# Seven rectangles of a rank comparison on GpSimd, their rows added up by ScalarE, and the diagonal mask in PSUM

**Trace summary.** How to read it: one execution, slowest core, us unless ns; L and a number is a source line. 1 busy time by engine, 2 the same in 40 slices (tenths; PEclk the granted TensorE clock), 3 DMA queues, 4 the chain that set the end, 5 groups by cost and what they waited for, 6 DMA issues and landing times.

```text
span 267.0 us, 3285 instructions; the slowest of 8 cores (262.5 to 267.0 us)
## 1 busy us (share of the span) xinstructions
PE 237.3 (89%) x989; PEld 87.7 (33%) x989; DVE 222.4 (83%) x318; ACT 130.1 (49%) x215; POOL 157.8 (59%) x84
## 2 busy tenths in 40 slices
PE   7969999989978999999999999999929994988790
PEld 3522233423222333333333343333312241333450
DVE  2750477398896989999999999999999997899994
ACT  1553603221792679448944794479401352131840
POOL 3000300016949998998999899989953791381101
PEclk9977999559998899999999999999976998699996
DMA  5995044400001442144314431443141000000002
GB/s 142 259 325 184 0 49 55 49 7 0 4 0 20 49 56 36 18 48 56 39 17 49 56 38 15 49 57 42 12 49 17 2 0 1 0 0 2 0 0 60
DMA packets 7832, 12.43 MB, mean 47 GB/s; under 512 B 2468, under 2 KB 2596, under 8 KB 7816
## 3 DMA queue, kind: packets, MB, share of 16 engines
q1 hardware_dynamic: 6992, 11.24, 25.5%
q10 hardware_dynamic: 824, 1.00, 1.4%
HBM read 6.07 MB, written 0.39 MB: 24 GB/s over the span
## 4 chain that ended last, share of the span: by engine, by line
PE 68%; DVE 12%; ACT 7%; DMA 5%; issue 5%; ACTq 1%; POOL 0%; DVEq 0%
PE psum L611 67%; DMA ssm_weights<-in_pack_ssm 5%; DVE states L1167 3%; ACT psum L482 2%; DVE states L1162 1%; DVE states L1041 1%; DVE stat L1131 1%; PE psum L645 1%; DVE x_sq L1136 0%; DVE gamma L1064 0%; DVE x_sq L1133 0%; DVE x_mid L1132 0%; DVE stat L1134 0%; DVE stat L1130 0%; ACT soft L452 0%
## 5 line engine op out<-in xcount | busy, mean ns | idle before, releaser
L482 ACT ACTIVATE psum<-psum,a_neg 128x512 f32<-128x512 f32 x96 | 60.3, 660 | 72.2 <-PE psum L611 71.9
L344 POOL TENSOR_TENSOR front<-states,c_all 128x1024 f32<-128x1024 f32 x23 | 53.9, 2359 | 45.9 <-DVE stat L1016 26.9
L611 PE MATMUL psum<-delta,pick 32*128 32x512 f32 x192 | 72.4, 665 | 0.0
L611 PE MATMUL psum<-du,pick 32*128 32x512 f32 x148 | 54.9, 695 | 10.2 <-DVE states L1041 8.9
L344 POOL TENSOR_TENSOR front<-gamma,c_all 128x1024 f32<-128x1024 f32 x24 | 56.4, 2362 | 7.5 <-DVE gamma L1064 4.8
L1041 DVE TENSOR_TENSOR states<-psum,b_all 128x1024 f32<-128x1024 f32 x37 | 44.7, 1209 | 8.0 <-PE psum L611 5.0
L1064 DVE TENSOR_TENSOR_SCAN states<-psum,states 128x512 f32<-128x512 f32 x38 | 45.5, 1246 | 0.6 <-ACT psum L482 0.5
L611 PEld LDWEIGHTS psum<-delta,pick 32*128 32x128 f32 x192 | 21.4, 189 | 32.7 <-issue 30.0
L611 PE MATMUL psum<-zeros 128*128 128x512 f32 x60 | 31.8, 633 | 0.0
L1064 DVE TENSOR_TENSOR_SCAN gamma<-psum,gamma,states 128x512 f32<-128x512 f32 x24 | 29.2, 1264 | 0.1
L611 PE MATMUL psum<-front,ssm_weights 128*32 128x512 f32 x192 | 28.8, 644 | 0.0
(11 more groups left out here) (134 smaller groups left out, 282.0 us busy)
## 6 DMA issues: line engine op xcount, KB each, us to landing
u_drive<-du SPq DMA_DIRECT2D x22, 256.0 KB
gamma<-in_gamma_t SPq DMA_DIRECT2D x8, 512.0 KB, 14.8
ssm_weights<-in_pack_ssm ACTq DMA_DIRECT2D x1, 708.0 KB, 13.4
front<-in_first SPq DMA_DIRECT2D x1, 504.0 KB, 5.0
ffn_weights<-in_pack_ffn SPq DMA_DIRECT2D x1, 360.0 KB, 13.2
out<-x_rms SPq DMA_DIRECT2D x1, 256.0 KB, 2.6
mix_weights<-in_pack_mix ACTq DMA_DIRECT2D x1, 128.5 KB, 9.2
resid<-in_txt ACTq DMA_DIRECT2D x1, 128.0 KB, 6.1
```

Source lines behind the costliest of these rows:

```text
L344: g_.tensor_tensor(y_part[:, J % 4, :, :], h[d][:, 2 * j:2 * j + 2, :], c_all[:, u % 2, :].rearrange("p (o t) -> p o t", o=1).to_broadcast ...
L482: a.activation(o[:, :], o[:, :], ACT.Exp, scale=a_neg[:, n:n + 1]).then_inc(decay_done, 1)
L611: return t_.matmul(o, lhsT, rhs, start=start, stop=stop, **kw)
```

**Starting point.**

| what | us |
|---|---|
| time, median of 3 runs (range) | 266.87 (266.24 to 269.95) |
| profiled execution, its own time | 268.76 |
| its span, slowest core (all cores 262.5 to 267.0) | 267.0 |
| busy: TensorE matmul / VectorE / GpSimd / ScalarE | 237.3 / 222.4 / 157.8 / 130.1 |
| last normalization, first and last start on VectorE | 243.97 to 248.38 |
| comparisons after it, first start to last end | 248.72 to 260.20 |
| first final step, end of the last addition | 260.24 to 263.37 |

**Reference program.**

```python
h = jnp.concatenate([tok(x), txt], axis=1)               # (8, 1536, 64)
h = h + attn(layernorm(h))                               # forward and backward scan
z = layernorm(h)
weights = (jnp.einsum('bsd,do->bso', z, wr) + br)[..., 0]
_, idx = jax.lax.top_k(weights, 768)
sel_idx = idx[:, :767]                                   # the top 767 of 1536
sel = take(z, sel_idx)
y = gelu(sel @ w1 + b1) @ w2 + b2
y = y * take(weights, sel_idx)
h = h + (zeros.at[sel_idx].set(y) + z)
```

**Patch.** Of the rectangles, five (tiles 6 to 10, with 640, 512, 384, 256 and 128 columns) and two (tiles 2 and 3 against tiles 4 to 11, 1024 columns each) go from VectorE to GpSimd, which writes 0 or 1 without a row sum. ScalarE copies each of them to a spare place with `accum_out`, which gives the row sum, at set places between the dense layers. GpSimd's three additions of inputs move behind the comparisons. The mask of the diagonal squares is copied by ScalarE into PSUM once, and VectorE reads it there; the transposed last chunk goes to another bank for that. TensorE's column sums are split in the same way.

```diff
-        PIECES = [*((j, j, NT) for j in (TC, TC + 1)), *((j, TC, NT) for j in range(TC)),
-                  *((j, j, NT) for j in range(TC + 2, NT)), *((j, j, TC) for j in range(TC))]
+        PIECES = [*((j, j, NT) for j in (TC, TC + 1)), *((j, TC, NT) for j in (0, 1)),
+                  *((j, j, j + 1) for j in range(TC + 2, NT)), *((j, j, TC) for j in range(TC))]
+        POOL_PIECES = [*((j, j + 1, NT) for j in range(TC + 2, NT - 1)), *((j, TC, NT) for j in (2, 3))]
+        MASK = SIDE[:, 0:P]
+        TURN3 = [SIDE, SIDE, LAST_OUT]
...
-            for m, c in enumerate(FINAL_ORDER):
+            def pool_compare(k):
+                j, lo, up = POOL_PIECES[k]
+                pool.wait_ge(scanned, 2 * NU * PAIRS)
+                pool.wait_ge(last_part, 1)
+                pool.wait_ge(state_added, TPC * NU)
+                pool.wait_ge(n3, N3_OPS * FINAL_ORDER.index(j // TC) + 14)
+                pool.wait_ge(row_copied, 2)
+                g_.tensor_scalar(higher[:, j, lo * P:up * P], w_row[:, lo * P:up * P], stat3[:, WT, j:j + 1], None,
+                                 ALU.is_le).then_inc(pool_compared, 1)
+            def add_inputs(m):
+                c = FINAL_ORDER[m]
                 pool.wait_ge(n3, N3_OPS * (m + 1))
                 g_.tensor_tensor(x_sum[:, tiles(c), :], resid[:, tiles(c), :], xl[:, tiles(c), :], ALU.add).then_inc(x_summed, 1)
+            for k in range(3):
+                pool_compare(k)
+            pool.wait_ge(n3, N3_OPS * NC)
+            for k in range(3, len(POOL_PIECES)):
+                pool_compare(k)
+            for m in range(NC):
+                add_inputs(m)
...
+            def sum_rows(k):
+                j, lo, up = POOL_PIECES[k]
+                act.wait_ge(pool_compared, k + 1)
+                act.wait_ge(gated, NU)
+                o = sum(P * (n - m) for _, m, n in POOL_PIECES[:k])
+                a.activation(spare[:, o:o + (up - lo) * P], higher[:, j, lo * P:up * P], ACT.Copy,
+                             accum_out=row_sum[:, 1, j:j + 1]).then_inc(rows_summed, 1)
+            act.wait_ge(xt_copied, 4)
+            act.wait_ge(ffn_in, 16)
+            a.activation(MASK, W["before"], ACT.Copy).then_inc(mask_copied, 1)
             root3(2)
             nc.scalar.preload_act_table_set("gelu_apprx_tanh_and_others")
             hidden(0)
             weight_row(2)
             turned(2)
+            for k in range(3):
+                sum_rows(k)
             hidden(1)
             ffn_out(0)
+            sum_rows(3)
             hidden(2)
             ffn_out(1)
+            sum_rows(4)
             ffn_out(2)
+            sum_rows(5)
+            sum_rows(6)
...
+            for k in range(3):
+                pool_ranks(k)
             ffn_out(0)
             ffn_out(1)
             hidden(2)
-            for k in range(2, 2 + TC):
+            for k in range(2, 4):
                 ranks(k)
             turn_out(0)
+            pool_ranks(3)
+            pool_ranks(4)
             ffn_out(2)
             turn_out(1)
-            for k in range(2 + TC, len(PIECES) - TC):
+            for k in range(4, len(PIECES) - TC):
                 ranks(k)
+            pool_ranks(5)
             turn_out(2)
+            pool_ranks(6)
...
-                    last = v.scalar_tensor_tensor(hi[:, j * P:(j + 1) * P], w_row[:, j * P:(j + 1) * P], w, W["before"],
+                    last = v.scalar_tensor_tensor(hi[:, j * P:(j + 1) * P], w_row[:, j * P:(j + 1) * P], w, MASK,
                                                   ALU.is_le, ALU.mult, accum_out=row_sum[:, 0, j:j + 1])
...
             dve.wait_ge(compared, len(PIECES))
+            dve.wait_ge(rows_summed, len(POOL_PIECES))
```

More of the change, by code:

```diff
@@ L206, in build @@
         compared, ranked = sem("compared"), sem("ranked")
+        pool_compared, rows_summed, mask_copied = sem("pool_compared"), sem("rows_summed"), sem("mask_copied")
         y_turned, final, out_ready, out_stored = sem("y_turned"), sem("final_step"), sem("out_ready"), sem("out_stored")
@@ L537, in turned @@
                     a.activation(xl_t[0:DM, cols(c)].rearrange("p (t o q) -> p t o q", o=2, q=P)[:, :, odd, :],
-                                 SIDE[DM * odd:DM * (odd + 1), 0:2 * P].rearrange("p (t q) -> p t q", q=P),
+                                 TURN3[m][DM * odd:DM * (odd + 1), 0:2 * P].rearrange("p (t q) -> p t q", q=P),
                                  ACT.Copy).then_inc(xt_copied, 1)
@@ L593, in ffn_out @@
                 last.then_inc(y_t_done, 1)
+            spare = xc[:, :, :].rearrange("p d t -> p (d t)").bitcast(BF16)
+            def sum_rows(k):
[8 more added lines that the diff above has]
+            a.activation(MASK, W["before"], ACT.Copy).then_inc(mask_copied, 1)
             root3(2)
@@ L821, in turn3 @@
                 pe.wait_ge(n3, N3_OPS * (m + 1))
-                pe.wait_ge(added, (NU - 2, NU - 1, NU - 1)[m])
+                pe.wait_ge(added, (NU - 2, NU - 1, NU)[m])
                 at_least(pe, row_copied, min(m, 1) + (m == 1))
@@ L826, in turn3 @@
                     t = TC * c + 2 * q
-                    last = t_.transpose(SIDE[:, q * P:(q + 1) * P], xl[:, t:t + 2, :].rearrange("p t d -> p (t d)"), ident)
+                    last = t_.transpose(TURN3[m][:, q * P:(q + 1) * P], xl[:, t:t + 2, :].rearrange("p t d -> p (t d)"), ident)
                 last.then_inc(turned3, 1)
@@ L915, in turn_out @@
                 pe.wait_ge(hid_done, 4)
+                pe.wait_ge(xt_copied, 2 * NC)
                 for t in range(TC * FINAL_ORDER[m], TC * (FINAL_ORDER[m] + 1), 2):
@@ L918, in turn_out, with count, ranks, pool_ranks @@
                 last.then_inc(y_turned, 1)
-            def ranks(k):
-                j, lo, up = PIECES[k]
-                pe.wait_ge(compared, k + 1)
+            def count(j, lo, up, stop=False):
                 for t in range(lo, up):
                     last = mm(bank[3][:, t:t + 1], higher[:, j, t * P:(t + 1) * P], ones_b[:, 0:1],
-                              start=False, stop=k == len(PIECES) - 1, skip_group_check=True)
+                              start=False, stop=stop, skip_group_check=True)
                 last.then_inc(ranked, 1)
+            def ranks(k):
+                pe.wait_ge(compared, k + 1)
+                count(*PIECES[k], stop=k == len(PIECES) - 1)
+            def pool_ranks(k):
+                pe.wait_ge(pool_compared, k + 1)
+                count(*POOL_PIECES[k])
             project(NU - 1)
@@ L1158, in compare @@
                 dve.wait_ge(n3, N3_OPS * FINAL_ORDER.index(j // TC) + 14)
-                dve.wait_ge(row_copied, 2 if up == NT else 3)
+                dve.wait_ge(row_copied, 2 if lo >= TC else 3)
+                dve.wait_ge(mask_copied, 1)
                 w, hi = stat3[:, WT, j:j + 1], higher[:, j, :]
                 if lo == j:
-                    last = v.scalar_tensor_tensor(hi[:, j * P:(j + 1) * P], w_row[:, j * P:(j + 1) * P], w, W["before"],
+                    last = v.scalar_tensor_tensor(hi[:, j * P:(j + 1) * P], w_row[:, j * P:(j + 1) * P], w, MASK,
                                                   ALU.is_le, ALU.mult, accum_out=row_sum[:, 0, j:j + 1])
@@ L1225, in _ @@
             dve.wait_ge(final, 3)
-            dve.wait_ge(ranked, len(PIECES))
+            dve.wait_ge(ranked, len(PIECES) + len(POOL_PIECES))
             v.tensor_tensor(q, bank[3][:, 0:NT], q, ALU.is_lt).then_inc(final, 1)
```

**Outcome.**

| | before | with the change |
|---|---|---|
| time, median (range), us | 267.82 (266.24 to 269.95), 4 runs | 273.14 (272.33 to 273.43), 4 runs |
| profiled execution, its own time / span of the slowest core, us | 268.76 / 267.0 | 273.43 / 270.6 |
| last step of the normalization to the first product with the kept weights, each core, us | 12.88 to 12.89 on all 8 | 16.44 to 16.45 on five, 17.38 to 17.39 on three |
| the last normalization, each core, us | 4.40 to 4.41 | 4.68 to 4.74 on the five, 5.08 to 5.15 on the three |

What follows compares the result with a forecast made beforehand. The prediction took ScalarE to replace VectorE as the end of the last stage: 263.7 us against 260.24, 3.5 us later. Sum: 266.9 + 3.5 = 270.4 us, range 267.6 to 272.4.

Steps and rivals of the forecast that it cites:

- VectorE is freed of 5 us and ready near 255.2 us: Last stage, VectorE: seven rectangles of 3968 columns leave it, about 5 us, so it is ready near 255.2 us, not 260.24.
- GpSimd ends its comparisons near 255 us and sets nothing: GpSimd's four rectangles behind the last normalization take 6 us, from 248.9 to about 255 us, and hold nobody up.
- ScalarE's sums cost 4.8 us in all; 1.9 ahead of the second hidden block and 2.25 behind the last output copy are on the path: ScalarE, seven row sums at 0.96 ns a column plus 0.14 us each: 4.8 us; first three 1.9, last two 2.25.
- ScalarE's idle time does not absorb the early sums, since it is time in which TensorE works on what they delay: ScalarE's waits of 2.10 and 1.25 us move along with TensorE's work; last output copy ends near 261.5 us, not 259.67.
- The first final step comes 3.5 us later: End of the last stage: after ScalarE's last two sums, at 263.7 us instead of 260.24, 3.5 us later.
- The diagonal may gain tenths from the mask in PSUM, and GpSimd beside the normalization may take them again: VectorE's first diagonal may gain some tenths of a us; GpSimd beside the last normalization may take them again.
- The last steps and the store follow unchanged: After the stage's sums: the five final steps and the store take the same time as before.
- It would pass 2% if each sum needed a second instruction of 0.2 us and a lower clock doubled the dense layers: Slow case: both together give some 274 us; slower by over 2% was given a chance of 0.14.

**Why the prediction was right in direction and a little short.**

The forecast was 1.3% slower, 270.4 us with a range from 267.6 to 272.4. Measured was a ratio of 1.017 (1.0129 to 1.0211), which on the 266.9 us that the forecast started from is 271.4 us. The median with the change, 273.14 us, lies 0.7 us above the range, but the kernel before came out 0.9 us higher too, at 267.82. The main cause of the loss is the one that the prediction named: ScalarE's row sums stand on the path that sets the end. With the seven sums taken out, and all of GpSimd's comparisons left in, the kernel took 1.0038 of the time before (0.9993 to 1.0083), and from the last step of the normalization to the first product with the kept weights 12.7 us on six of eight cores, against 16.4 us with the change and 12.9 before.

- *VectorE is freed of 5 us and ready near 255.2 us.* Right: ready at 255.45 us on the slowest core, and then idle for 8.71 us.
- *GpSimd ends its comparisons near 255 us and sets nothing.* Right in its part behind the normalization: it ended at 256.39 us, 2.93 ns a column (7.13 us for 2432) where 2.5 was taken, and its last sum started only at 262.93.
- *ScalarE's sums cost 4.8 us in all; 1.9 ahead of the second hidden block and 2.25 behind the last output copy are on the path.* Right: 1.96 and 2.19 us, and 5.07 us for all seven. Each sum is a copy (0.72 us for 640 columns, 1.06 for 1024) and a separate read of the accumulator of 0.19 us, of which about 0.1 us shows. For the copy, the Trainium skill (ScalarE: Activation LUTs, "What ACT_TABLE_LOAD costs") gives 186 ns and 0.833 ns a column, from which an estimate for 1024 columns is 1.04 us; the trace agrees with 1.04 and 1.06.
- *ScalarE's idle time does not absorb the early sums, since it is time in which TensorE works on what they delay.* Right for the three early ones: the output copy of the last block ended 1.82 us later, measured from the normalization, of their 1.96. The waits shrank from 2.10 and 1.25 us to 1.57 and 0.81, about what the two short sums placed in them took (0.51 and 0.41 us); those two the idle time did absorb, and the sum of the forecast gave them no price. Moved to a place where ScalarE really waited for TensorE, the early sums cost nothing to be seen: 13.6 to 13.8 us from the normalization to the first final step on six cores, 15.4 before the move.
- *The first final step comes 3.5 us later.* Right for the stage it was taken from: 3.57 us more from the last step of the normalization on five cores.
- *The diagonal may gain tenths from the mask in PSUM, and GpSimd beside the normalization may take them again.* This is the term that was mis-sized: it was set to zero in the sum. The first diagonal square fell from 0.81 to 0.35 us. On five cores it then waited 0.52 to 0.57 us for the mask, so it gave nothing there; on the other three it waited 0.18 us or not at all. GpSimd made the normalization longer by 0.3 us on those five cores and by 0.7 on the three, and behind it TensorE ran at half the granted clock on the three, for another 0.94 us. With both places of the sums cleared but GpSimd's three early comparisons left, four cores of eight were still late (13.95 to 15.4 us against 12.7 to 12.9) and the time 0.65% over the kernel before; with these comparisons held until the normalization was over as well, all eight were on time (12.7 us), at 1.0027 (0.9997 to 1.0056).
- *The last steps and the store follow unchanged.* They took about 0.37 us less, from the first product to the end. On the five cores this cancels the longer normalization, and that the stage lost just the 3.5 us of the forecast there is luck in these two terms.
- *It would pass 2% if each sum needed a second instruction of 0.2 us and a lower clock doubled the dense layers.* Both came in part: the second instruction is there, with about 0.1 us of it on the path, and is contained in the 5.07 us; the clock fell on three of eight cores, for 0.94 us.

So on five cores the sum of the stage is 0.3 (normalization) + 3.57 (sums) - 0.37 (end) = 3.5 us; on three, 0.7 + 4.5 - 0.37 = 4.8 us. With the half microsecond by which an execution grew outside the span of its slowest core (2.1 to 2.8 us against 1.7 to 2.0, cause not shown), both lie within the interval of the measured loss, 3.5 to 5.7 us. How often a late core is also the slowest of an execution was not measured.

Where did the 5 us go that VectorE gained? They were off the path but for 0.2 us. Before, VectorE's comparisons ended at 260.20 us and the last output copy on ScalarE at 259.67: two paths that end almost together. In the run without the sums and in the run with the early comparisons held back, the first product still came 12.7 us after the normalization, held by the dense layers, the turn of the output and the last column sums. Taking work from one of two paths that end together gains only the distance between them.

Why GpSimd slows the normalization is shown in part. On the three late cores the step that forms the mean starts inside GpSimd's second comparison and ends with it, on core 0 at 239.40 us where the comparison ends at 239.38; it takes 0.50 to 0.56 us instead of 0.17. These are the three cores on which the diagonal square hardly waited for the mask, so that the normalization came 0.4 us earlier behind the start of GpSimd's comparisons. On the five others the mean starts only about 0.1 us before that comparison ends, and takes 0.17 us as before. The subtraction behind it takes 0.70 to 0.78 us on all eight, before 0.42. The Trainium skill (SBUF — State Buffer, "SBUF: two separate sides") has VectorE and GpSimd share one pair of SBUF ports, as an exclusive lock for a whole instruction, which a VectorE operation takes in a 2-port mode or against a reading GpSimd operation when both its inputs lie in SBUF. The trace agrees in the mean of the late cores, but not in the subtraction: on the slowest core it ran from 244.72 to 245.42 us, within GpSimd's third comparison of 1.24 us, which ended at 245.81 (the profile's times on GpSimd are rough). And on one core of the run with the two long rectangles back on VectorE the mean took 0.17 us in the middle of the second comparison.

**What to carry to other kernels.**

Before work is moved off the engine that ends last, find the path that ends next to last: the distance between the two is the most that can be gained, here 0.2 us of 5. Idle time of the receiving engine counts only where it waits for something that the moved work does not delay; in front of the next link of a chain it is no idle time. And an engine that is given work beside a serial stretch of another can slow that stretch (here 4.41 us became 4.7 to 5.15), so start such work after it.

**What the runs showed of the hardware.**

- TensorE's granted clock fell from 1.00 to 0.50 on some cores behind waits of 1.5 to 2.2 us, and eight small products took 1.65 to 2.08 us for 1.16. On the waits of 1.12 us no core of any run lost its clock there. But the length of the wait alone does not decide it: with the early sums moved, core 7 waited 1.87 us and the products after it took 1.16 us, and of ten waits of 2.16 us for the second hidden block only one was followed by slow products.
- A row sum by ScalarE's `accum_out` is two instructions in the trace; the second, the read of the accumulator, is 0.19 us whatever the width.
- GpSimd's comparison took 2.84 us for 1024 columns on the slowest core, VectorE's with a row sum 1.28 us.
